# Two transformer blocks in one launch: own places for the last projection weights, residual loads one per tile, per-piece waits in the FFN's second product, split copies of the softmax bound

## What was changed

- The last four of the 160 weight tiles of `f1` and `pj` get other places: tiles 156 and 157 lie over one half of `BR` and are loaded after tile `f2` 6 of the last strip; 158 and 159 use places 0 and 1 and are loaded after the first two of the last eight projection tiles.
- The eight residual loads of the last strip's output tiles (24 to 31) are issued one after each of the stores 16 to 23, where all eight were issued together ahead of the first projection tile of strip 2.
- The first tile of each strip's `f2` waits, piece by piece, for those four `f1` tiles that the piece reads, where its first piece waited for all 32.
- Between QKV and attention: one FFN tile goes ahead of the last two norm products; two norms move one tile earlier; the 16 small copies that spread the softmax bound are made in two halves, behind the first two and behind the first four pieces' tiles (a tile is two pieces).

```diff
+A_SLOTS = [a % 4 for a in range(156)] + [4, 5, 0, 1]
+def a_turn(a):
+    return A_SLOTS[:a + 1].count(A_SLOTS[a])
+def a_weights(c, a):
+    b = A_SLOTS[a]
+    return c.WR[:, 1024 * b:1024 * (b + 1)] if b < 4 else c.WX[:, 1024 * (b - 4):1024 * (b - 3)]
@@ sp_program
-        if x == ("pj", 2, 0):
-            e.wait_ge(c.sNM, 24)
-            for i in range(24, 32):
-                load_x1(i)
...
             store(k, n)
             if 2 <= k < 22:
                 load_x1(k + 2)
+            if k == 16:
+                e.wait_ge(c.sNM, 24)
+            if 16 <= k < 24:
+                load_x1(k + 8)
             k += 1
@@ pool_program
+        if x == ("f2", 3, 6):
+            e.wait_ge(c.sFT, n + 1)
+            load_a(156)
+            load_a(157)
-        if x[0] != "f2" and na < len(a_order):
+        if x[0] != "f2" and na < 156:
...
+        if x[0] == "pj" and x[1] == 3 and x[2] < 2:
+            e.wait_ge(c.sFT, n + 1)
+            load_a(158 + x[2])
@@ pe_program
-            if s == 3 and t == 21:
+            if s == 3 and t == 20:
                 norms(7, 0, 2)
-    norms(7, 2, 4)
...
-                e.wait_ge(c.sNR, 30)
+                e.wait_ge(c.sNR, 29 + n)
...
-                if i == 0:
-                    e.wait_ge(c.sFE, n)
+            if i == 0:
+                e.wait_ge(c.sFE, order.index(("f1", s, 4 * q + 3)) + 1)
...
-    for x in pre:
+    for x in pre[:2]:
+        work(x)
+    norms(7, 2, 4)
+    for x in pre[2:]:
         work(x)
@@ dve_program
-            if s == 3 and k >= 14:
-                red(7, k - 14)
+            if s == 3 and 13 <= k < 15:
+                red(7, k - 13)
...
-    (the 16 copies of NB into NMR and NBX, then NBP = min)
...
-    for x in pre:
+    for x in pre[:2]:
+        tile(x)
+    e.wait_ge(c.sNA, 2)
+    bound(0)
+    bound(1)
+    for x in pre[2:4]:
+        tile(x)
+    bound(2)
+    bound(3).then_inc(c.sNB, 1)
+    e.wait_ge(c.sNB, 3)
+    e.tensor_tensor(out=c.NBP[:, :], in0=c.NMR[:, 0:8], in1=c.NBX[:, :], op=ALU.min).then_inc(c.sNB, 1)
+    for x in pre[4:]:
         tile(x)
```

More of the change, by code:

```diff
@@ L38 @@
     "sQT", "sVE", "sQE", "sNS", "sNT", "sNR", "sNB", "sNA",
-    "sR0", "sR1", "sR2", "sR3", "sB0", "sB1", "sFT", "sFE",
+    "sR0", "sR1", "sR2", "sR3", "sR4", "sR5", "sB0", "sB1", "sFT", "sFE",
     "sVO", "sSC", "sEX", "sMK", "sPV", "sCP", "sLR", "sNM",
@@ L164, in build_nc @@
     c.BR = at("BR", 8192, FP8, RW + 8 * KB)
+    c.WX = at("WX", 2048, BF16, RW + 8 * KB)
     c.AO = at("AO", 8192, BF16, RW + 16 * KB)
@@ L234, in build_nc @@
         c.sSP = [c.sSP0, c.sSP1, c.sSP2, c.sSP3]
-        c.sR = [c.sR0, c.sR1, c.sR2, c.sR3]
+        c.sR = [c.sR0, c.sR1, c.sR2, c.sR3, c.sR4, c.sR5]
         c.sB = [c.sB0, c.sB1]
@@ L591, in load_a @@
         i = a_order[a]
-        e.dma_start(out=c.WR[:, 1024 * (a % 4):1024 * (a % 4 + 1)],
-                    in_=c.wa[128 * i:128 * (i + 1), :]).then_inc(c.sR[a % 4], 16)
+        e.dma_start(out=a_weights(c, a), in_=c.wa[128 * i:128 * (i + 1), :]).then_inc(c.sR[A_SLOTS[a]], 16)
     for a in range(4):
@@ L809, in work @@
         if q == 0:
-            e.wait_ge(c.sR[a % 4], 16 * (a // 4 + 1))
+            e.wait_ge(c.sR[A_SLOTS[a]], 16 * a_turn(a))
             if kind == "pj" and i == 0:
                 e.wait_ge(c.sNM, 8 * (s + 1))
+        wt = a_weights(c, a)
         for g in range(4 * q, 4 * q + 4):
             rhs = hs(c, s, g, 1) if kind == "f1" else ao(c, s, g)
-            mm = e.matmul(pb, c.WR[:, 1024 * (a % 4) + 128 * g:1024 * (a % 4) + 128 * (g + 1)],
-                          rhs, start=(g == 0), stop=(g == NCH - 1))
+            mm = e.matmul(pb, wt[:, 128 * g:128 * (g + 1)], rhs, start=(g == 0), stop=(g == NCH - 1))
         if q == 1:
@@ L1337, in dve_program @@
     e.tensor_tensor(out=c.NB[:, 0:4], in0=c.NMR[:, 0:4], in1=c.NMR[:, 4:8], op=ALU.mult).then_inc(c.sNB, 1)
[L1338 to L1347, removed]
     gr, pre, per, post, order = c.plan
@@ L1402, in divide, with bound @@
         e.tensor_tensor(out=ao(c, s, p), in0=c.CB[:, :], in1=c.RR[:, :], op=ALU.mult).then_inc(c.sNM, 1)
-    for x in pre:
+    def bound(q):
+        for h, t in ((0, c.NMR), (1, c.NBX)):
+            for v in range(2):
+                o = 64 * v + 32 * h
+                mm = e.tensor_scalar(out=t[32 * q:32 * q + 32, v:v + 7:2], in0=c.NB[o:o + 32, 0:4],
+                                     scalar1=-1.0, scalar2=None, op0=ALU.mult)
+        return mm
+    for x in pre[:2]:
[10 more added lines that the diff above has]
+    for x in pre[4:]:
         tile(x)
```

## What the kernel has to compute

```
xn = layernorm(x)
x  = x + (xn @ Wv.T) @ Wo.T + FFN0(xn)      # FFN0: layernorm, 8-bit weights dequantized, silu, 4096 wide
xn = layernorm(x)
a  = causal softmax attention of xn, 16 heads of 64;  a @ Wproj.T + b_proj
h  = relu(xn @ W1.T + b1)                    # 4096 wide
f  = quant16(quant8(h) @ quant8(W2).T + b2)
x  = x + (a @ Wproj.T + b_proj) + f
```

## Where the time went without the edit

| | before |
|---|---|
| time, median of 3 runs | 1456.72 us (1456.57 to 1457.02) |
| the profiled execution's own time | 1459.18 us |
| its span, slowest core (core 3) | 1457.6 us |
| spans of cores 0 to 7 | 1452.4, 1440.0, 1442.8, 1457.6, 1454.1, 1444.4, 1452.7, 1445.4 us |
| TensorE busy | 1388.1 us, 95% of the span |
| VectorE, ScalarE, GpSimd busy | 638.3, 582.0, 152.8 us |
| chain that ended last | PE 87%, DMA 4%, DVE 3%, ACT 2%, issue 2% |
| `XO<-x1sp`, 32 loads of 256 KB | median 6.4 us from issue to landing (2.0 to 17.6) |
| `WR<-wa`, 160 loads of 256 KB | median 5.0 us from issue to landing |
| mean granted TensorE clock, core 3 | 0.982 |

### Profiler output for the unedited kernel

One profiled execution on the slowest core, in us unless ns is written; L12 is line 12 of the kernel. 1 busy time (PEld: TensorE's weight loads), 2 busy tenths in 40 slices (PEclk: granted clock), 3 DMA queues, 4 the chain that ended last, 5 costly groups with the idle time before them and its releaser, 6 DMA issues.

```text
span 1457.6 us, 19493 instructions; the slowest of 8 cores (1440.0 to 1457.6 us)
## 1 busy us (share of the span) xinstructions
PE 1388.1 (95%) x6752; PEld 588.4 (40%) x6752; DVE 638.3 (44%) x977; ACT 582.0 (40%) x637; POOL 152.8 (10%) x241
## 2 busy tenths in 40 slices
PE   4898979999999999999899999999999999799998
PEld 1343434444444444444343444344434344243343
DVE  7586730640643596333566225442153311243214
ACT  4666123023013333333256454545444444344441
POOL 0000000000000003550022001220012200022000
PEclk8899989999999999999999999999999999899999
DMA  9410795745732536760377127871188711687314
GB/s 266 143 58 1 217 278 151 235 125 150 224 123 59 153 95 185 261 224 8 73 105 112 46 87 156 146 103 45 58 168 145 102 49 59 159 158 104 72 44 101
DMA packets 64477, 183.89 MB, mean 126 GB/s; under 512 B 7408, under 2 KB 7536, under 8 KB 60800
## 3 DMA queue, kind: packets, MB, share of 16 engines
q0 software_dynamic: 29792, 73.41, 28.2%
q1 hardware_dynamic: 34592, 109.24, 23.4%
HBM read 214.08 MB, written 20.97 MB: 161 GB/s over the span
## 4 chain that ended last, share of the span: by engine, by line
PE 87%; DMA 4%; DVE 3%; ACT 2%; issue 2%; SPq 1%; DVEq 0%; ACTq 0%; POOLq 0%
PE PS L815 16%; PE PS L801 15%; PE PS L675 14%; PE PS L702 13%; PE PS L852 9%; PE PS L770 8%; PE PS L833 5%; PE PS L764 4%; DMA XO<-x1sp 2%; PE PS L622 1%; DMA SC<-fc1s 1%; PE PS L625 1%; DMA X<-x 1%; PE PS L744 1%; ACT H L935 1%
## 5 line engine op out<-in xcount | busy, mean ns | idle before, releaser
L1058 ACT ACTIVATE PT<-PS,NBP 128x2048 bf16<-128x2048 f32 x96 | 188.6, 1965 | 213.5 <-PE PS L833 206.9
L675 PE MATMUL PS<-H,W1B 128*128 128x512 bf16 x1024 | 238.2, 390 | 23.9 <-ACT Y L941 9.3
L815 PE MATMUL PS<-H,WR 128*128 128x512 bf16 x1024 | 236.7, 379 | 4.6 <-DVE Y L1377 3.7
L801 PE MATMUL PS<-Y,BR 128*128 128x512 fp8e4 x1024 | 233.4, 379 | 3.0 <-DVE Y L1377 3.0
L702 PE MATMUL PS<-Y,W2B 128*128 128x512 bf16 x1024 | 223.3, 380 | 2.7 <-DVE X L1217 2.7
L941 ACT ACTIVATE Y<-PS,CO 128x512 bf16<-128x512 f32 x128 | 87.5, 687 | 277.0 <-PE PS L675 277.0
L675 PEld LDWEIGHTS PS<-H,W1B 128*128 128x128 bf16 x1024 | 100.6, 99 | 153.3 <-issue 42.8
L592 POOL DMA_DIRECT2D WR<-wa x160 | 84.5, 528 | 705.5 <-PE PS L815 650.9
L1064 ACT ACTIVATE PT<-PS,NBP 128x1024 bf16<-128x1024 f32 (+3 forms) x128 | 94.6, 790 | 146.5 <-PE PS L833 146.5
L702 PEld LDWEIGHTS PS<-Y,W2B 128*128 128x128 bf16 x1024 | 100.0, 98 | 123.4 <-issue 3.4
L815 PEld LDWEIGHTS PS<-H,WR 128*128 128x128 bf16 x1024 | 98.8, 98 | 121.9 <-issue 9.3
(11 more groups left out here) (109 smaller groups left out, 1014.5 us busy)
## 6 DMA issues: line engine op xcount, KB each, us to landing
WR<-wa POOLq DMA_DIRECT2D x160, 256.0 KB, 5.0
ZI<-w2l POOLq DMA_DIRECT2D x16, 1024.0 KB, 7.5
BR<-w SPq DMA_DIRECT2D x32, 512.0 KB, 3.2
x1sp<-X SPq DMA_DIRECT2D x4, 2048.0 KB, 6.5
XO<-x1sp SPq DMA_DIRECT2D x32, 256.0 KB, 6.4
out<-XO SPq DMA_DIRECT2D x32, 256.0 KB, 5.7
TI<-fc1q SPq DMA_DIRECT2D x12, 512.0 KB, 8.6
TT<-fc1s SPq DMA_DIRECT2D x12, 512.0 KB, 12.1
```

The source lines that it names most:

```text
L675: mm = e.matmul(bank(c, i % 4), c.W1B[:, 1024 * g + 128 * fo:1024 * g + 128 * (fo + 1)], hs(c, s, g, 1), start=(g == 0), stop=(g == NCH - 1))
L801: mm = e.matmul(pb, c.BR[:, 4096 * (b % 2) + 128 * g:4096 * (b % 2) + 128 * (g + 1)], c.Y1[:, W * g:W * (g + 1)], start=(g == 0), stop=(g ...
L815: mm = e.matmul(pb, c.WR[:, 1024 * (a % 4) + 128 * g:1024 * (a % 4) + 128 * (g + 1)], rhs, start=(g == 0), stop=(g == NCH - 1))
L1058: e.activation(out=c.PT[:, 2048 * (t % 2):2048 * (t % 2 + 1)], in_=c.PS[:, 0:2048], func=AF.Exp, scale=0.125, bias=c.NBP[:, p:p + 1]).then ...
```

## A guess before measuring

TensorE was taken to set the time; removed waits of 8, 3, 3 and 2 us sum to 16, less 1 taken back, written as 1456.7 - 15.5 = 1441 us. Range: 1436 to 1449 us in 8 of 10 cases.

## On the chip

Run time went down by 1.0%.

The changed kernel is faster by 1.0%: the ratio to the kernel before is 0.9897 with a 95% interval of 0.9873 to 0.9921, so 15.0 us off 1456.7 us (11.5 to 18.5). The two undisturbed executions took 1439.91 and 1443.52 us; the median of all four, 1494.08 us, contains two in which the cores of one die ran at a granted clock of 0.85 and 0.92, as in some executions of the kernel before too, and those are left out here.

What follows compares the result with a forecast made beforehand.

Steps and rivals of the forecast that it cites:

- That TensorE's waits lie on the path: Where the change acts, TensorE's few waits lie on the chain that ends last, so the removed waits sum to 16 us.
- The residual: At strip 2's projection tiles, spreading eight loads removes a 7.1 us TensorE wait and some 2 us of slow matmuls: 8 us.
- the 1 us for the bytes: Same DMA bytes now fall among strip 2's projection tiles, with stores and weight loads: 1 us taken back from the gain.
- its usual 6.4 us: With residual loads spread one per tile, the next tile's load should take 6.4 us and land in time.
- queued behind: The next tile's load, behind eight 256 KB residual loads, lets VectorE stand for 11.34 us and TensorE for 7.1 us.
- Between QKV and attention: Waits of 1.8 and 2.6 us shrink through a filling tile and earlier VectorE emptying; some 1.2 us stay; gain 3 us.
- The second product: Three waits ahead of it, 3.0 us together, vanish because the first piece needs only four early tiles: 3 us.
- The end: At the kernel's end, weight waits of 1.56 and 0.26 us vanish, with some restart: 2 us.
- The way to the other side: Doubled loads delay weight and residual tiles by 2 us at each of eight projection tiles, ending at 1458 us; slower: 0.02.

## Looking back

### Why the prediction was right, and which terms were off

The prediction was 1441 us, 15.5 us under before, and 15.0 us (11.5 to 18.5) were measured. Its own terms, 8, 3, 3 and 2 us less the 1 us taken back, come to 15 us, not 15.5; nothing hangs on that. The main cause of the outcome is that waits of TensorE, which is busy 95% of the time, went away together with slow matmuls behind them. From the last matmul of the key products (the last key product) to the end the mean core takes 722.2 us where it took 735.2, 10.4 us less of waits and some 2.5 us less of busy time, and the worst core 725.1 where it took 740.2. Four parts make it up and add within the noise: each run by itself the residual loads issued one per tile gave 4.2 us, the waits per piece in the second product 3.8, the part between QKV and attention 3.2, and the end gives 2.3 by the traces, 13.5 together. With only the residual loads put back as one burst into the changed kernel, 9.8 us of the 15.0 were left.

**That TensorE's waits lie on the path, so that their sum is the gain.** Right. The sum of the parts shows it, and so does the mean core: with the waits per piece alone, 3.0 us of waits in front of the second product went, and the mean core became 2.8 us shorter from the last key product on (3.8 us of the kernel's time, interval 2.5 to 5.1).

**The residual: 7.1 us of waiting, about 2 of slow matmuls behind it, 8 us in sum, 1 taken back.** The mechanism was right, the size was not: issued one per tile the loads gave 4.2 us alone and some 5.2 with the rest of the change. The term that was off is the 1 us for the bytes. Spread, they still fall among the projection tiles of strip 2, a stretch of 52 us in which the DMA engines are then 0.89 to 0.96 busy and move 194 to 209 GB/s, and the weights come late there: 2.6 us of waiting on the mean core where 1.2 us were before, 5.2 us on the worst. Moved into the second product of the last strip, where the DMA engines are 0.16 busy in the kernel before, the same eight loads gave 9.3 us by themselves, and TensorE then waits for weights among the projection tiles for 0.15 us on the mean core. These 9.3 us are more than the 8 of the forecast, but they also hold waits for weights that the kernel before already had there, 1.5 to 2.2 us on the cores that the burst hit. The forecast also gave the load that had stood behind the burst, tile 18's, its usual 6.4 us: in the changed kernel it took 4.5 us on core 1, while later ones of the stage took up to 13.3 us and still landed in time.

**That the load "queued behind" the eight is what costs.** Right for the hole, and shown: with the same eight loads issued at the same time but those of tiles 18 and 19 ahead of them, no residual is waited for longer than 1.4 us. The time fell by 2.9 us only; on five cores TensorE waited 2.1 to 3.2 us for weights in the stage. Before, the load of tile 18 took 17.6 us from issue to landing, with eight in front of it, while the four weight loads issued from GpSimd's own queue between 1244 and 1256 us took 9.3 us in the median. The Trainium skill, "DMA: Bandwidth & Descriptors", section "Queues, rings and completion order", says that a DMA engine takes turns between the queues for which it has work, and its section "Two DMAs through the same engine are not ordered" that within one queue descriptors start in order; by both, a late load waits behind its own queue's burst and is only slowed by another queue's, and the two durations agree.

**Between QKV and attention: 3 us.** 3.2 us were measured alone. It was foreseen that some 1.2 us of the waits stay; 1.04 us do (0.65 and 0.39). What was missed is that on two cores before, and on others in other runs, the clock fell behind the wait and 1.5 us more went by; with that the mean core gained 3.5 us.

**The second product: 3 us.** 3.8 us alone; all three waits of 1.0 us went, and no other wait for VectorE came in their place. The waits for weights were 1.0 us longer on the mean core, and no run shows whether that belongs to this part.

**The end: 2 us.** By the traces 2.3 us from the last scores on, on the mean core, and every core of a kernel with this part took 28.8 to 28.9 us there, against 30.3 us or more without it. It was not measured alone, but the other three parts without the residual gave 9.8 us, which leaves 2.8 us when 3.8 and 3.2 are taken off.

**The way to the other side: the doubled loads cost 2 us at each of the eight projection tiles.** The effect exists and is far smaller: with the residual loads issued one per tile alone, the weight waits of the whole stage grew by 1.4 us on the mean core, not by 16.

So the total was met to within a microsecond partly because errors cancelled: the residual gave about 2 us less than forecast, the other three parts together about 1.8 us more. That it was met so closely is luck for another reason too, since the interval of the measured gain is 7 us wide.

### What to carry to other kernels

A load that is needed soon must not be issued behind a batch that is needed late on the same queue: look in the trace for the time from issue to landing of the first load behind the batch, here 17.6 against 6.4 us. When such a batch is spread, do not only ask where it fits in the order of tiles, but where the DMA engines are idle: one per tile in a stretch then 0.89 to 0.96 busy gave 4.2 us, two per tile in a stretch 0.16 busy gave 9.3 us. The share is a hint and no proof, since three cores at 0.95 waited for no weights when the burst stayed and the two urgent loads went ahead of it. Where TensorE is at 95%, small waits do add up, if the span is compared from the last point that all versions share, and over all cores, since a single core's span also holds what happened to it earlier.

### What the runs showed of the hardware that was not expected

One core of nearly every pair (0 and 1, 2 and 3, 4 and 5, 6 and 7) comes late out of layer 0, and it is that one that the burst hits. In the kernel before, the last matmul of layer 0 starts between 532.7 and 540.0 us, and the last key product starts at 714.5 and 710.3, 712.4 and 717.5, 716.9 and 710.2, 713.3 and 712.5 us on the four pairs. In the kernel with only the part between QKV and attention changed, whose burst is the same, the pairs start at 717.4 and 710.5, 711.1 and 717.4, 710.9 and 717.7, 714.7 and 710.9 us; the later core of each then waits 3.1, 4.9, 5.1 and 5.9 us at the residual, the earlier 1.5, 0.9, 1.0 and 1.8 us. An exception is a pair that started only 0.5 us apart, in the kernel with only the waits per piece changed: its later core waited 2.5 us, its earlier one 6.6 us. Which core is late changes from run to run. The Trainium skill, "HBM Reference", section "Specifications (TRN2)", says that two cores of a pair share the bandwidth of one memory; that the later core's burst runs into its partner's traffic would fit that, but no run here moved one core against the other, and it stays open.

A wait need not be long to cost more than itself, and the cost can come late. At the first projection tiles of strip 2 in the kernel before, the first four matmuls behind waits of 5.7 to 7.1 us took 1.86 or 1.87 us, and behind waits of 1.4 to 3.2 us for the residual they took 1.02 us. But behind the 3.17 us, on core 5, the slow ones only came later: the granted clock was 0.80 in the first 2 us after the wait, 0.50 in the next 2 us, and four matmuls took 1.62 us there. Between QKV and attention a wait of 2.63 us, which follows another of 1.8 us, was followed by 5.10 us for 16 matmuls on core 0 and by 3.61 us on core 3 of the same execution. On core 2 the clock fell behind the first of these two already, to 0.51; eight matmuls took 3.33 us where 1.89 are usual, and the second wait was then 0.98 us, so that core 2 took 12.7 us from the last key product to the first scores and core 3 12.6 us.
